# A two-layer decoder on eight cores: sums that wait for one clip instead of all, and eleven dummy matmuls instead of six

## The chip, the cores and the metric

The kernel runs on the 8 cores of one Trainium2 chip, four on each of its two dies, in one launch with no traffic between the cores. Four sequences are computed; two cores share one, and each of the two returns half of it. The metric is the device time of the slowest core in microseconds (us).

Each core has five engines with a queue of its own: TensorE (PE in the rows; PEld are its weight loads), VectorE (DVE), ScalarE (ACT), GpSimd (POOL) and SyncE (SP), which here issues the DMAs. A queue is worked off strictly in order, and an instruction can wait for semaphores, which the instructions of other engines raise.

## The reference

The input `x` is (4, 256, 128), the context (4, 256, 96). There are two layers, each with an attention, a cross attention and a mixture of experts, every one on the layer-normed stream and added to it:

```python
x = x + L0_attn(layernorm(x))        # stage A: windowed attention, 16 heads
x = x + L0_xattn(layernorm(x), ctx)  # stage B: cross attention, 8 heads
x = x + L0_ffn(layernorm(x))         # stage C: 16 experts, 2 chosen, and a shared one
x = x + L1_attn(layernorm(x))        # stage D: retention with decay and group norm
x = x + L1_xattn(layernorm(x), ctx)  # stage E: cross attention, 16 heads
x = x + L1_ffn(layernorm(x))         # stage F: 8 experts, 2 chosen
```

The change lies in stages E and F. Stage E:

```python
attn = clip(einsum('bhqd,bhkd->bhqk', q, k) * scale, -1e4, 1e4)
attn = softmax(attn)
x = einsum('bhqk,bhkd->bqhd', attn, v) @ Wo + bo
```

Stage F: `h = silu(xs @ w1) * (xs @ w3)` for each expert, with `xs` the token times its router weight, then `y = h @ w2`, summed over the experts.

## The kernel before

Stages A to D work on all 256 tokens of a sequence, E and F on the 128 tokens that the core returns. Everything is in float32 except the dummy matmuls. Each engine has a table of small steps, and one list, `PLAN` (lines 143 to 146 hold most of its part for E and F), gives the order: every engine walks through the same list and does those steps that it has. So the order of the names in the list is the order in each engine's queue, and an entry such as `F.busy.6.6` is a step with numbers. Waits are written in the steps; `due(name, stage, k)` is the count that a semaphore must have reached after `k` such steps of the stage.

Stage E handles its 16 heads in `PAIRS` = 4 pairs of blocks of the probabilities tile `pT` (128 x 1024 elements a pair):

- `s2` (`scores_exp`, TensorE, line 576) computes the transposed scores, in two rounds of two pairs each, after the queries were shifted by the row maxima (`mt`, line 554).
- `p` (`exponentials`, ScalarE, line 868) takes the exponential of one pair from PSUM into `pT`.
- `pc` (`clip`, VectorE, line 1071) clips one pair in place, which carries out the reference's clip.
- `den` (`cross_sums`) and `pv` (`cross_values`) are both done by `cross_part` on TensorE (line 589): for a pair, eight matmuls of 128 x 32 weights and 128 columns, four of which stand side by side in the four column groups of the array. Each float32 matmul shows as two records. `den` has ones as weights (`ones_e`) and collects the softmax sums in PSUM bank 1, `pv` has the values (`ve`) and collects the output in bank 0. All four pairs add into the same bank, and only the last raises the semaphore.
- `on` (`normalise`, VectorE): the reciprocal of the sums (`rden`, line 1083), then the output times it (`oT`, line 1087).
- `yi` and `y` (`residual_in`, `project_out`, TensorE, lines 627 to 635): residual and output projection.

The list has `E.pc E.den E.p E.pv` for each pair, so in TensorE's queue the sums and the values of a pair alternate. `cross_values` waits for the clip of its own pair, `due(ready, stage, k + 1)`.

Stage F has few tokens and many small steps: router logits (`lg`, line 678), gate and up projections (`gu`, line 692), routing on VectorE, `gw` (line 1174) which weighs gate and up, `th` on ScalarE, `tu` on GpSimd (line 447), `h` (`hF`, line 1153, VectorE). TensorE then turns the hidden values (`ht`, line 743), ScalarE copies them (`hTF`, line 895), and TensorE multiplies by the down weights (`z`, line 735). VectorE copies the result (`xo`, line 1180), and it is stored.

`busy` steps (`keep_busy`, line 475) are dummy matmuls on TensorE: bf16, 128 x 128 weights and 512 columns of a tile of zeros (`idle_in`), into a PSUM bank that is free at the time. `F.busy.6.6` is six of them into bank 6. They wait for nothing but the tile's first fill, and nothing reads their result.

Of the kernel before, what the change touches and what calls it, by code (L numbers as in the profile page):

```python
# [117 lines left out]
def due(name, stage, k=None):  # L118

    per = COUNTS[name]  # L120
    if stage == "E" and name in AHEAD:
        per = {"E": per["E"]}
    return sum(n for st, n in per.items() if st < stage) + (per[stage] if k is None else k)
# [5 lines left out]
for name in """  # L129
    B.clear B.clear A.busy.7.9 A.stats A.aggr A.stats A.aggr A.root A.root A.xn A.xn A.turn A.xnT A.busy.2.1 A.turn A.xnT1  # L130
    A.busy.2.1 A.bias A.qz A.qkv A.kz A.scores A.max A.max A.max A.vs B.kp B.kv E.kv A.exp A.share A.share A.share A.share A.share
    A.share B.lift B.lift A.turn_p A.pT A.pT A.pT A.o A.oT A.yi A.yi B.kz E.lift A.y A.y E.kp E.kz B.stats B.stats B.aggr B.busy.2.4
    B.root B.aggr B.root E.lift B.xn B.xn E.lift B.turn B.xnT B.turn B.xnT1 B.q E.lift B.rb B.rb B.busy.7.2 B.qzA B.qzV B.s1 B.s1
    B.mx E.kx B.s1 B.mx B.mt B.busy.6.2 B.qdA B.mx B.s2 B.p B.mx B.mt B.busy.4.1 B.qdV B.p B.s2 B.ks B.ks B.pv B.pv B.den B.den B.p
    B.ks B.on B.p B.on B.pv B.den B.den B.pv B.on B.clear B.yi B.yi B.y B.on C.stats B.sel C.aggr B.y C.busy.6.7 C.root C.stats
    C.aggr C.root C.xn C.xn C.turn C.xs C.xnT C.xs C.turn C.xnT1 C.lg C.route C.gu C.th C.gu C.busy.5.2 C.route C.pl C.gu C.th C.ga
    C.pick C.h C.pick C.pick C.weigh C.gu C.z C.th C.ga C.weigh C.h C.busy.5.2 C.gu C.cw3 C.cw3 C.cw3 C.cw3 C.cw3 C.th C.ga C.h C.gu
    C.th C.ga C.h C.th C.cwt C.cwT C.ga C.h C.gu C.cb C.cb C.ga C.h C.th C.gu C.cwh C.cwh C.z C.z C.cb C.ga C.th C.cwh C.z C.h C.cwh
    C.gu C.z C.ga C.th C.cb C.cwh C.z C.h C.cwh C.z C.ga C.cwh C.h C.z C.cwh C.z C.sum C.sum D.busy.1.8 D.stats D.aggr D.stats
    D.root D.aggr D.root D.xn D.xn D.turn D.xnT D.turn D.xnT1 D.qkv D.lift D.lift D.vp D.lift D.vs D.lift D.s1 D.lift D.s1 D.sm D.st  # L140
    D.stA D.sm0 D.ub D.mask D.mask D.mask D.ownx D.ownx D.o D.busy.3.2 D.o D.o D.o D.st2 D.o D.busy.3.3 D.st2 D.st2 D.st2 D.owno
    D.owno D.av D.busy.3.4 D.gv D.gv D.gv D.gr D.gv D.norm D.yi D.y E.busy.3.8 E.stats E.aggr E.root E.xn E.rb E.cen E.cen E.cen
    E.cen E.cen E.cen E.turn E.xnT E.q E.busy.3.2 E.qzA E.qzA E.s1 E.s1 E.mx E.s1 E.mx E.busy.3.2 E.cl E.mt E.busy.4.3 E.qdA E.s2
    E.mx E.p E.mx E.cl E.mt E.busy.1.2 E.qdV E.s2 E.p E.pc E.den E.p E.pv E.pc E.den E.pv E.p E.pc E.den E.pv E.pc E.den E.pv E.on
    E.on E.yi E.busy.4.1 E.y F.stats F.aggr F.root F.xnT F.lg F.gu F.gu F.route F.route F.pick F.pick F.nml F.pl F.pick F.pick
    F.weigh F.weigh F.gw F.gw F.tu F.th F.gw F.gw F.tu F.busy.6.6 F.h F.th F.ht F.h F.ht F.z F.hT F.z F.out F.hT
""".split():
    stage, step, *numbers = name.split(".")
    PLAN.append((stage, step, sum(p[:2] == (stage, step) for p in PLAN)))
    if step == "busy":  # L150
        BUSY[stage, PLAN[-1][2]] = [int(n) for n in numbers]
# [11 lines left out]
def bass_decoder_kernel(nc, x, ctxT, rows, wctx, packs, out):  # L163
    with ExitStack() as ctx:
# [5 lines left out]
        def sem(name, stage=None):  # L170

            if stage == "E" and name in AHEAD:
                name += "_ahead"
            if name not in sems:
                sems[name] = ctx.enter_context(nc.semaphore(name))
            return sems[name]
# [284 lines left out]
        def _(pe):  # L461
# [119 lines left out]
            def cross_part(stage, k, banks, lhs, name, added=False):  # L581

                pairs = PAIRS // COUNTS["o"][stage]
                slot = k % 2 if stage == "B" else k
                for t in range(1 if added else NT):
                    for c in range(QUADS):
                        n = 2 * k + c // 2
                        p = kS[:, n, c % 2 * P:(c % 2 + 1) * P] if added else pT[:, n, (2 * t + c % 2) * P:(2 * t + c % 2 + 1) * P]
                        last = mm(ps[32 * c:32 * c + 32, banks[stage][k // pairs], 0:P], lhs(HEADS[stage] // QUADS * c + slot, slot, t), p,  # L589
                                  start=(k % pairs == 0 and t == 0), stop=(k % pairs == pairs - 1 and t == (0 if added else NT - 1)),  # L590
                                  skip_group_check=True)
                if k % pairs == pairs - 1:
                    last.then_inc(sem(name), 1)

            def cross_sums(stage, k):

                if k == 0:
                    pe.wait_ge(sem("mx"), due("mx", stage))
                    pe.wait_ge(sem("qdV"), due("qdV", stage))
                    pe.wait_ge(sem("ones_set"), 32 // DB + 32 // DE)  # L600
                added = stage == "B" and k < PAIRS - 1
                if added:
                    pe.wait_ge(sem("ks"), due("ks", stage, k + 1))
                else:
                    ready = "p" if stage == "B" else "pc"
                    pe.wait_ge(sem(ready), due(ready, stage))
                cross_part(stage, k, SUM_BANK, lambda h, j, t: ones[stage][:, j, :], "den", added)

            def cross_values(stage, k):
# [194 lines left out]
            def head_average(stage, k):  # L804
                pe.wait_ge(sem("st2"), due("st2", "D"))
                mm(ps[:, 5, 0:3], W["d_avg"], st2[:, :], start=True, stop=True).then_inc(sem("av"), 1)

            todo = {"turn": turn, "busy": keep_busy, "kp": keys_project, "kv": values_project, "mt": shift_queries,
                    "s2": scores_exp, "pv": cross_values, "den": cross_sums, "yi": residual_in, "y": project_out, "lg": logits, "gu": gate_up, "ht": turn_hidden,
                    "z": down, "cwt": turn_weights, "cb": spread_weights, "st": retention_state, "av": head_average,  # L810
                    ("B", "q"): cross_queries, ("E", "q"): cross_queries,
# [587 lines left out]
```

## Time and profile before

| | |
|---|---|
| median of 3 timed runs | 100.66 us (100.43 to 101.97) |
| profiled execution, device time | 100.36 us |
| its slowest core (core 3), first to last instruction | 98.5 us |
| its fastest core (core 0) | 96.5 us |
| TensorE matmuls busy on core 3 | 81.8 us, 750 records |
| VectorE, ScalarE, GpSimd busy on core 3 | 59.6, 28.0, 19.0 us |

Times of the profile count from the start of a core's span. The device time of the profiled execution is 1.86 us above the span of its slowest core. The profile gives the granted clock of TensorE as a share of 2.4 GHz; it has the levels 1.00 (2.4 GHz) and 0.50 (1.2 GHz), and a value between is a mean over a stretch. Matmuls are pipelined and their ends are modelled, so distances are best read from start to start.

### The profile page before, as it was taken

To read this page: it belongs to the slowest core of one execution; us is meant where nothing else is said; L and a number is where in the kernel's file an instruction comes from. 1 tells how busy PE (TensorE), PEld (TensorE's weight loads), DVE (VectorE), ACT (ScalarE), POOL (GpSimd) and SP (SyncE) were. 2 spreads that over 40 slices of the span, in tenths; PEclk is the share of its full clock that TensorE was granted. 3 is DMA by queue.
4 is the path that set the end of the run, shared out by engine and by line. 5 is a ranking of instruction groups with operands and counts; after the bars stand their busy time and mean duration, and the time that the engine had idled before them with its cause. 6 is when DMAs were issued, how large, how long until landed. Compare 5 with 4: busy or idle time off the path is not lost.

```text
span 98.5 us, 1936 instructions; the slowest of 8 cores (96.5 to 98.5 us)
## 1 busy us (share of the span) xinstructions
PE 81.8 (83%) x750; PEld 54.4 (55%) x750; DVE 59.6 (61%) x177; ACT 28.0 (28%) x69; POOL 19.0 (19%) x43
## 2 busy tenths in 40 slices
PE   5969997878799879999996899978978609989390
PEld 1328883554597468858871725444335309966070
DVE  1343837379559748879666689756297750168801
ACT  5114654102675116241101151001204860011320
POOL 7432008940000400400004027022000000001500
PEclk9999999999999999999999999999999985999965
DMA  2979999910000000000000000000000000000000
GB/s 47 207 207 234 344 301 323 344 67 3 0 0 7 0 0 0 0 7 0 0 0 0 0 3 7 0 0 0 0 0 3 0 0 7 7 0 0 0 0 27
DMA packets 1673, 5.28 MB, mean 54 GB/s; under 512 B 320, under 2 KB 928, under 8 KB 1536
## 3 DMA queue, kind: packets, MB, share of 16 engines
q1 hardware_dynamic: 1664, 5.15, 17.9%
q8 instruction: 6, 0.10, 0.4%
q14 instruction: 3, 0.02, 0.1%
HBM read 5.09 MB, written 0.07 MB: 52 GB/s over the span
## 4 chain that ended last, share of the span: by engine, by line
PE 56%; DVE 20%; ACT 7%; issue 5%; POOL 5%; DMA 3%; DVEq 0%; POOLq 0%
PE ps L689 8%; PE ps L475 5%; PE ps L589 5%; PE ps L726 5%; ACT pT L868 4%; DMA first<-x_dram 3%; POOL rstd L399 3%; DVE rden L1083 3%; PE ps L573 2%; PE ps L535 2%; PE ps L576 2%; PE ps L538 2%; PE ps L797 2%; PE ps L775 2%; PE ps L735 2%
## 5 line engine op out<-in xcount | busy, mean ns | idle before, releaser
L475 PE MATMUL ps<-idle_in 128*128 128x512 bf16 x72 | 20.9, 411 | 1.2 <-DVE idle_in L1292 1.2
L399 POOL TENSOR_TENSOR rstd<-mv,neghalf 128x1 f32<-128x1 f32 x10 | 5.4, 551 | 52.1 <-DVE mv L982 52.0
L475 PEld LDWEIGHTS ps<-idle_in 128*128 128x128 bf16 x72 | 7.3, 106 | 8.1 <-issue 3.1
L689 PE MATMUL ps<-xnT,pack 128*128 128x256 f32 x36 | 9.0, 387 | 0.0
L868 ACT ACTIVATE pT<-ps 128x1024 f32<-128x1024 f32 x8 | 7.8, 1022 | 3.5 <-PE ps L573 1.9
L825 ACT COPY xnT<-ps 128x128 f32<-128x128 f32 x6 | 1.6, 266 | 23.0 <-PE ps L468 15.4
L689 PEld LDWEIGHTS ps<-xnT,pack 128*128 128x128 f32 x36 | 6.5, 190 | 1.2 <-issue 0.2
L887 ACT ACTIVATE th<-ps 128x256 f32<-128x256 f32 x9 | 3.5, 384 | 9.5 <-PE ps L689 9.1
L1059 DVE TENSOR_REDUCE shift_E<-ps 128x4 f32<-128x1024 f32 x4 | 4.7, 1219 | 2.0 <-PE ps L538 2.0
L589 PE MATMUL ps<-pT,ones_e 128*32 128x128 f32 x64 | 3.4, 345 | 2.8 <-DVE pT L1071 2.8
L1083 DVE RECIPROCAL rden<-ps 128x128 f32<-128x128 f32 x3 | 2.9, 950 | 4.8 <-PE ps L589 4.8
L1059 DVE TENSOR_REDUCE shift_B<-ps 128x4 f32<-128x1024 f32 x4 | 4.6, 1217 | 1.5 <-PE ps L535 1.5
L726 PE MATMUL ps<-pack,hT 128*128 128x128 f32 x36 | 5.1, 283 | 0.0
L726 PEld LDWEIGHTS ps<-pack,hT 128*128 128x128 f32 x36 | 4.7, 191 | 0.6 <-DVE hT L1159 0.2
L1142 DVE SCALAR_TENSOR_TENSOR ga<-th,ps 128x256 f32<-128x256 f32 x9 | 3.7, 415 | 2.0 <-ACT th L887 2.0
L589 PEld LDWEIGHTS ps<-pT,ones_e 128*32 128x32 f32 x64 | 2.4, 138 | 3.2 <-issue 3.2
L468 PE MATMUL ps<-first,xn 128*128 128x128 f32 x9 | 2.9, 322 | 1.3 <-DVE xn L986 1.3
L535 PE MATMUL ps<-kC_B,qC_B 32*128 32x256 f32 x32 | 3.1, 393 | 0.9 <-DVE shift_B L1059 0.6
L468 PEld LDWEIGHTS ps<-first,xn 128*128 128x128 f32 x9 | 1.2, 139 | 4.7 <-DVE xn L986 4.6
L1147 DVE SCALAR_TENSOR_TENSOR hT<-ga,ps 128x256 f32<-128x256 f32 x9 | 3.8, 417 | 0.1
L413 POOL TENSOR_SCALAR kE<-kC_E,pack 128x256 f32<-128x256 f32 x4 | 3.6, 924 | 0.4 <-ACT kC_E L843 0.4
L1229 DVE TENSOR_TENSOR scm<-ps,pack 128x1024 f32<-128x1024 f32 x3 | 3.5, 1217 | 0.4 <-PE ps L775 0.4
(195 smaller groups left out, 150.7 us busy)
## 6 DMA issues: line engine op xcount, KB each, us to landing
pack<-pack_dram SPq DMA_DIRECT2D x1, 1736.0 KB, 12.4
pack<-pack_dram SPq DMA_DIRECT2D x1, 897.0 KB, 14.1
pack<-pack_dram SPq DMA_DIRECT2D x1, 772.0 KB, 15.6
pack<-pack_dram SPq DMA_DIRECT2D x2, 192.0 KB, 10.5
rows_sb<-rows_dram SPq DMA_DIRECT2D x1, 320.0 KB, 6.1
wctx_sb<-wctx_dram SPq DMA_DIRECT2D x1, 288.0 KB, 5.0
pack<-pack_dram SPq DMA_DIRECT2D x1, 257.5 KB, 4.2
first<-x_dram SPq DMA_DIRECT2D x1, 192.0 KB, 3.3
```

Of the source, the lines that this page charges most:

```text
L399: G.tensor_tensor(rstd[:, k:k + 1], mv[:, k, 1:2], neghalf[:, 0:1], ALU.pow).then_inc(sem("rs"), 1)
L468: tr(ps[:, T_BANK[stage][k], 0:P], xn[:, k, :], ident).then_inc(sem(f"xt{k}"), 1)
L475: mm(ps[:, bank, :], idle_in[:, 0:P], idle_in[:, :], start=True, stop=True)
L535: last = mm(ps[:, S1_BANK["B"][r][g], T * SEQ:(T + 1) * SEQ], qC["B"][row_tile(g), T, r * P:(r + 1) * P], kC["B"][row_tile(g), T, :], star ...
L589: last = mm(ps[32 * c:32 * c + 32, banks[stage][k // pairs], 0:P], lhs(HEADS[stage] // QUADS * c + slot, slot, t), p, start=(k % pairs == ...
L689: last = mm(ps[:, k % 4, n * SEQ:(n + 1) * SEQ], lhs, xnT[:, :], start=True, stop=True)
L726: last = mm(ps[:, 7, t * DM:(t + 1) * DM], hT[:, k, t * P:(t + 1) * P], w, start=(k == 0 and t == 0), stop=(k == BLOCKS), skip_group_check ...
L868: A(pT[:, 2 * k:2 * k + 2, :], two_banks(*S2_BANK[stage][k]), ACT.Exp, scale=(DM // HEADS[stage]) ** -0.5).then_inc(sem("p"), 1)
L1059: V.tensor_reduce(o, scores, AX.X, ALU.max, negate=True).then_inc(sem("mx"), 1)
L1083: step_done(V.reciprocal(rden[:, u], ps[:, SUM_BANK[stage][u], 0:P]), "sums")
L1142: V.scalar_tensor_tensor(ga[:, k % 2], th[:, k % 3], 1.0, ps[:, k % 4, 0:SEQ], ALU.add, ALU.mult).then_inc(sem("ga"), 1)
L1147: V.scalar_tensor_tensor(hT[:, k], ga[:, k % 2], 0.5, ps[:, k % 4, SEQ:2 * SEQ], ALU.mult, ALU.mult).then_inc(sem("h"), 1)
```

## The change

There are two edits. In `cross_sums`, which serves stages B and E, the wait of step `k` in the branch that is not `added` asks for the count after `k + 1` steps instead of after all of the stage. In stage B this branch is only taken for the last pair, where both counts are the same, so only stage E changes. And the dummy matmuls of stage F are eleven instead of six.

```diff
@@ -143,7 +143,7 @@
-    F.weigh F.weigh F.gw F.gw F.tu F.th F.gw F.gw F.tu F.busy.6.6 F.h F.th F.ht F.h F.ht F.z F.hT F.z F.out F.hT
+    F.weigh F.weigh F.gw F.gw F.tu F.th F.gw F.gw F.tu F.busy.6.11 F.h F.th F.ht F.h F.ht F.z F.hT F.z F.out F.hT
@@ -603,7 +603,7 @@
                     pe.wait_ge(sem("ks"), due("ks", stage, k + 1))
                 else:
                     ready = "p" if stage == "B" else "pc"
-                    pe.wait_ge(sem(ready), due(ready, stage))
+                    pe.wait_ge(sem(ready), due(ready, stage, k + 1))
                 cross_part(stage, k, SUM_BANK, lambda h, j, t: ones[stage][:, j, :], "den", added)
```

The place of the first edit is this piece of TensorE's queue in stage E, from the second round of scores to the third pair's values. `pc` is the semaphore of the clips; the rows don't give the count waited for.

```order
L576 MATMUL ps<-qS_E,kC_E 128x256 [waits p,qdV,mx]
L576 MATMUL ps<-qS_E,kC_E 128x256 x7
L589 MATMUL ps<-pT,ones_e 32x128 [waits ones_set,pc,qdV,mx]
L589 MATMUL ps<-pT,ones_e 32x128 x7
L589 MATMUL ps<-pT,ve 32x128 [waits qdV,vs_ahead,mx,pc]
L589 MATMUL ps<-pT,ve 32x128 x7
L589 MATMUL ps<-pT,ones_e 32x128 [waits pc]
L589 MATMUL ps<-pT,ones_e 32x128 x7
L589 MATMUL ps<-pT,ve 32x128 [waits pc]
L589 MATMUL ps<-pT,ve 32x128 x7
```

These rows read the same in both kernels: nothing moves on any engine. Every row with `ones_e` waited for four clips and now waits for one, two, three and four.

The place of the second edit is TensorE's queue in stage F, between the gate and up projections (L692), the turning of the hidden values (L743) and the down projection (L735):

```order
 L678 MATMUL ps<-pack,xnT 128x8
 L692 MATMUL ps<-pack,xnT 128x256 x4
-L475 MATMUL ps<-idle_in 128x512 x6
+L475 MATMUL ps<-idle_in 128x512 x11
 L743 MATMUL ps<-first,hF 128x128 x4
 L735 MATMUL ps<-pack,hTF 128x128 x4
```

Five matmuls more stand ahead of the turning. The other engines' queues are the same row for row.

## Rows read from the trace of the kernel before

**Rows 1.** Cores: span and mean granted clock, the fastest and the slowest.

```profile
core 0: 96.5 us, clock 0.998
...
core 3: 98.5 us, clock 0.961
```

**Rows 2.** Chain of waits, core 3: start us, us, what.

```profile
78.32 1.95 ACT pT L868 x2
...
80.30 0.70 DVE pT L1071
...
81.14 4.66 PE ps L589 x112
...
85.82 0.97 DVE rden L1083
...
87.16 0.50 PE ps L634 x2
...
94.13 2.04 PE ps L735 x8
```

**Rows 3.** Order of time, core 3: start us, us, instructions; idle time before in brackets.

```profile
77.04 0.69 DVE L1071 TENSOR_SCALAR pT<-pT 128x1024 f32<-128x1024 f32 x1
...
77.15 1.15 PE L576 MATMUL ps<-qS_E,kC_E 32*128 32x256 f32 x16 [0.35 <-ACT pT L868]
...
79.38 0.69 DVE L1071 TENSOR_SCALAR pT<-pT 128x1024 f32<-128x1024 f32 x1 [0.73 <-ACT pT L868]
```

**Rows 4.** Busy time by stretch, core 3; at the end clock, DMA share, GB/s.

```profile
78.30:81.10 2.80, 0.00 (x0) 0.00 (x0) 1.74 (x3) 1.94 (x2) 0.00 (x0) 0.90 0.00 0
81.10:84.00 2.90, 2.86 (x56) 2.90 (x60) 0.00 (x0) 0.00 (x0) 0.00 (x0) 0.50 0.03 6
84.00:86.00 2.00, 2.00 (x80) 1.93 (x72) 0.18 (x1) 0.00 (x0) 0.00 (x0) 1.00 0.03 8
...
90.00:94.10 4.10, 2.35 (x12) 0.90 (x10) 3.00 (x8) 1.25 (x5) 1.41 (x2) 1.00 0.00 0
94.10:96.20 2.10, 2.03 (x8) 1.73 (x8) 0.00 (x1) 0.32 (x1) 0.00 (x0) 0.53 0.00 0
```

**Rows 5.** Order of time on TensorE, core 3, two groups at clock 1.00.

```profile
84.70 0.63 PE L589 MATMUL ps<-pT,ve 128*32 128x128 f32 x16
85.13 0.63 PE L589 MATMUL ps<-pT,ones_e 128*32 128x128 f32 x16
```

**Rows 6.** Order of time on TensorE, core 2, two groups at clock 0.50.

```profile
82.33 1.11 PE L589 MATMUL ps<-pT,ones_e 128*32 128x128 f32 x16
83.18 1.11 PE L589 MATMUL ps<-pT,ve 128*32 128x128 f32 x16
```

**Rows 7.** Order of time on TensorE, core 0, from the last values group.

```profile
84.06 0.63 PE L589 MATMUL ps<-pT,ve 128*32 128x128 f32 x13
85.11 0.41 PE L589 MATMUL ps<-pT,ve 128*32 128x128 f32 x3 [0.42 <-issue]
...
86.21 0.39 PE L634 MATMUL ps<-oT,wc 128*128 128x128 f32 x2
```

**Rows 8.** Order of time on VectorE, core 0, the reciprocal.

```profile
84.33 0.96 DVE L1083 RECIPROCAL rden<-ps 128x128 f32<-128x128 f32 x1 [3.47 <-PE ps L589]
```

**Rows 9.** Busy time by stretch, core 0; no DMA of the kernel's own is under way.

```profile
82.00:82.50 0.50, 0.50 (x28) 0.50 (x23) 0.00 (x0) 0.00 (x0) 0.00 (x0) 1.00 0.17 33
```

**Rows 10.** Chain of waits, core 0.

```profile
81.00 3.69 PE ps L589 x125
...
93.08 1.17 PE ps L735 x8
```

**Rows 11.** Order of time, core 3, the dummies and what follows them on TensorE.

```profile
90.12 1.46 PE L475 MATMUL ps<-idle_in 128*128 128x512 bf16 x6
...
93.22 0.77 PE L743 MATMUL ps<-first,hF 128*128 128x128 f32 x4 [1.64 <-DVE hF L1153]
```

**Rows 12.** Instructions on the tile pT, core 3: ns min/median/max, first and last start.

```profile
L868 ACT ACTIVATE pT<-ps x8: 1018/1024/1025, 25.4 to 79.2; 128x1024 f32<-128x1024 f32 x8
```

## The prediction

> **What bounds the kernel now.** I read the cores first, then the chain of waits of the slowest one, then the order of time around the two edits, and last the granted clock stretch by stretch.
>
> The cores say that the slowest, core 3, spans 98.5 us at a mean granted clock of 0.961 and that the fastest, core 0, spans 96.5 us at 0.998 [rows 1]. All cores run the same program, so a good part of these 2 us is clock, and a sum made on one core has to be held against another.
>
> The chain of core 3 runs, in the second cross attention, through the last two exponentials on ScalarE (78.32 to 80.27 us), the last clip on VectorE (80.30 to 81.00), then 4.66 us of sums and values on TensorE, and only then the reciprocal of the sums at 85.82 [rows 2]. The order of time shows why that TensorE piece is so long: the clip of the first pair starts at 77.04, the score matmuls of the second half end at 78.30 and the third clip starts at 79.38 [rows 3], yet no sum starts before 81.14. In the stretch from 78.30 to 81.10 TensorE has no matmul at all, while ScalarE and VectorE work [rows 4]. The first sum stands in TensorE's queue ahead of all seven groups behind it, and it waits for the fourth clip. So 2.8 us of TensorE are lost, and eight groups that could have been spread over the clips come in one block behind the last.
>
> The block also meets a lower clock: 0.50 on core 3 from 81.10 to 84.00 [rows 4]. A group of 16 matmul records takes 85.13 - 84.70 = 0.43 us at clock 1.00 [rows 5] and 83.18 - 82.33 = 0.85 us at the half clock of core 2 [rows 6]. Of the two levels these are 2.4 and 1.2 GHz. The fall comes after the stretch without matmuls, and the clock is back at 1.00 in the stretch from 84.00, when nothing but these groups had run [rows 4].
>
> **First edit: each sum waits for its own pair's clip.** No instruction is added or moved. What is queued behind the wait is the whole rest of TensorE's queue; who waits for it is the reciprocal, then everything after.
>
> The new times on core 3 follow from the old ones. The score matmuls end at 78.30; clip 0 ended at 77.73 and clip 1 before 79.38, so the first two pairs' four groups run from 78.30 to 78.30 + 4 x 0.43 = 80.0. Clip 2 ends at 79.38 + 0.69 = 80.07 [rows 3]; with the 0.14 us that lay between the last clip's end (81.00) and the first sum (81.14) [rows 2], pair 2 starts at 80.21 and its two groups end at 81.07. Pair 3's clip still ends at 81.00, so its sum starts at 81.14 as the first sum did, with nothing in its way. From that sum to the reciprocal there is 85.82 - 85.13 = 0.69 us at full clock [rows 2, 5]. The reciprocal starts at 81.83 instead of 85.82: **3.99 us less** on core 3. Core 0 held its clock throughout: its sums started at 81.00, took 3.69 us for 125 records [rows 10], and its reciprocal started at 84.33 [rows 8]; there the same step gives 84.33 - 81.00 - 0.69 = 2.64 us. So 2.6 us are six groups taken off the path, and the rest, 1.35 us on core 3, is the clock.
>
> This needs the clock to stay at 1.00. I take that it does: the 2.8 us without a matmul [rows 4] become gaps of 0.2 us at most, and groups of this very kind raised the clock on cores 2 and 3 [rows 5, 6].
>
> Does the overlap slow ScalarE or VectorE? The eight exponentials on the tile of probabilities take 1018 to 1025 ns [rows 12], and this takes in those of the first cross attention, where values already run between them. I cost it at nothing; whatever it costs would come on top twice at most, for the last two exponentials.
>
> A second cost comes from running fast. On core 0 TensorE stopped within the last values group: 13 records from 84.06, then "issue" idle time, the last three at 85.11, 4.11 us after the block began at 81.00 [rows 7, 10]. Nothing that the profile shows was awaited, and an instruction transfer had passed at 82.00 to 82.50 [rows 9]. I read it as the queue running out of instructions. In the new order the block starts at 78.30, so the same supply would let the last three records go at 78.30 + 4.11 = 82.41. The normalised output waits for the reciprocal too, which ends at 81.83 + 0.97 = 82.80 [rows 2], so that one is covered but for 0.1. But TensorE has the residual and a dummy matmul still to run: on core 0 the output projection came 86.21 - 85.11 = 1.10 us after the restart [rows 7], which gives 83.51, against 87.16 - 3.99 = 83.17 by the chain [rows 2]. So this costs 0.34 us at the most, and nothing if the supply starts earlier. I take the upper end, since core 0 is the only core that ran the whole block at full clock, and it stopped.
>
> The Trainium skill ("Runtime: NRT & Kernel Launch", Instruction fetch mechanics) states that the sequencer fetches the next block of instructions while it executes the current one, and that the cost is mostly hidden. The trace does not agree on core 0, where TensorE stood still for 0.42 us with "issue" as the cause. By the rule the sum below would be 0.34 us lower, 95.5 us.
>
> **Second edit: eleven dummies instead of six.** These stand behind the gate and up projections and ahead of the turning of the hidden values, which waits for VectorE. The six take 1.46 us from 90.12, so at most 0.243 us each; then TensorE is idle for 1.64 us until 93.22 [rows 11]. Five more take at most 1.22 us, within that idle time: nothing, with 0.42 us to spare. The first edit moves all of this together, so the cover stays. If the cover is gone because the clock is at half, eleven take up to 11 x 0.486 = 5.35 us, until 95.47, or 2.25 us late.
>
> What they can bring is the clock of the end. On core 3 it was 1.00 from 90.00 to 94.10 and 0.53 from 94.10 to 96.20 [rows 4], and the eight records of the last projection took 2.04 us [rows 2], where core 0 needed 1.17 us [rows 10]. The fall follows the idle time of 1.64 us, of which 0.42 is left. **0.87 us less** on core 3, nothing on a core that held its clock. The first edit also moves the tail by 4 us against whatever the clock goes by, so that either edit may get the credit.
>
> **The sum**, on core 3: 98.5 - 3.99 - 0.87 + 0.34 = 93.98 us. The profiled execution took 100.36 us, 1.86 more than this span: 95.84 us, say **95.8**. Core 0, by its own rows, goes to 96.5 - 2.64 less what the stop cost it, under 93.9, so core 3 stays a fair slowest core. The median of the three timed runs, 100.66, lies 0.30 above the profiled one; part of that is likely clock, which the change takes away, so I don't add it. Against the median this is 4.8% less, well over the 2% that a measurement of this kernel can tell from no change.
>
> **Rivals.**
>
> *The clock still falls in the new block.* For it: it fell in the present block on core 3 [rows 4], and the reason may be something other than the idle stretch. Against it: there is no idle stretch left. Pair 2 would take 80.21 + 2 x 0.85 = 81.91, the last sum 0.85 and the way from there to the reciprocal 0.69 - 0.43 = 0.26 more, 83.02 instead of 81.83: 1.2 us, so 97.0 us; with a half clock in the last projection as well, 97.9.
>
> *The clock still falls in the tail only.* The dummies end early and the hidden values' turning is short. This gives 95.8 + 0.87 = 96.7 us if it meets the slowest core.
>
> *The change does not do what it says*, because something else holds the first sum. It also waits for the maxima and the shifted queries, but these lie before the score matmuls that precede it. Only the tail would gain: 99.5 us.
>
> *Slower.* The one mechanism is the dummies at half clock. They stand in the queue ahead of work on the path, and cost 2.25 us where the clock is at half when they start. If the clock fell around 78 us and stayed down, the sums would go 78.30 + 6 x 0.85 = 83.40, then 0.85 + 0.26 to the reciprocal at 84.51, only 1.3 us less than now, and with 2.25 us lost at the dummies the time is 100.36 - 1.3 + 2.25 = 101.3 us or more. It decides from the point where a dummy takes more than (0.243 x 6 + 1.64) / 11 = 0.28 us. Against it: all rows up to 94.10 on core 3 after its rise show 1.00 [rows 4].
>
> **How the numbers follow.** Forecast, both edits as costed: 0.80, from 95.2 (no stop of the queue, the 0.1 or 0.2 us by which cores differ) to 96.3 (0.30 of the median added, 0.2 for overlap). Clock falls in the tail only: 0.07, 96.7. Clock falls in the block: 0.07, 97.0 to 97.9. Nothing from the sums: 0.04, 99.5. Slower: 0.02, 101.3. The range reaches from 95.1 to 97.2, over the forecast, the tail case and half of the block case. Faster by over 2% (below 98.65) are the first three, 0.94; within 2%: 0.04; slower: 0.02.
>
> **What would show it.** In the profile after: sums starting near 78.3 us, three waits of TensorE on clips of 0.2 us or less, the reciprocal at about 81.8; a granted clock of 1.00 in all of the last 20 us on nearly all cores, and mean clocks near 0.99; the spans of the cores within some 0.6 us; a possible "issue" idle time on TensorE in the last values group on most cores; eleven dummies ending about 0.4 us before the first hidden value is ready; the last projection at 1.17 us. The prediction is wrong if the block still meets a half clock, if the queue stops for longer than on core 0, or if exponentials or clips lengthen under the matmuls.

## The result and the profile after

| | before | after |
|---|---|---|
| median of the timed runs, same chip | 100.55 us (100.26 to 101.97, 4 runs) | 95.60 us (95.44 to 95.77, 4 runs) |
| profiled execution, device time | 100.36 us | 95.47 us |
| spans of the cores | 96.5 to 98.5 us | 93.0 to 93.6 us |
| mean granted clock of the cores | 0.961 to 0.998 | 0.999 to 1.000 |

The ratio is 0.9524, 95% interval 0.9491 to 0.9558: faster. An execution in which cores of one die ran at a mean clock of only 0.81 to 0.84, or whose time lay over 1.5% above the fastest of its kernel, counts in no ratio here and in no measurement below; the 101.97 us above is one, and without it the median before is 100.43 us.

The profiled execution is again 1.87 us above its slowest span, so the whole difference lies within the cores. The cores, against [rows 1]:

```profile
core 0: 93.2 us, clock 1.000
...
core 3: 93.6 us, clock 1.000
```

The reader is to see two things: the spans are shorter, and they have drawn together, because no core loses its clock any more.

The order of time of core 3 after, around the sums, answers to [rows 2, 3, 5]:

```profile
76.81 1.15 PE L576 MATMUL ps<-qS_E,kC_E 32*128 32x256 f32 x16 [0.35 <-ACT pT L868]
...
77.89 0.65 PE L589 MATMUL ps<-pT,ones_e 128*32 128x128 f32 x16
77.98 1.94 ACT L868 ACTIVATE pT<-ps 128x1024 f32<-128x1024 f32 x2 [0.40 <-PE ps L576]
...
79.79 0.38 PEld L589 LDWEIGHTS ps<-pT,ones_e 128*32 128x32 f32 x16 [0.22 <-DVE pT L1071]
79.79 0.64 PE L589 MATMUL ps<-pT,ones_e 128*32 128x128 f32 x16
79.95 0.69 DVE L1071 TENSOR_SCALAR pT<-pT 128x1024 f32<-128x1024 f32 x1 [0.22 <-ACT pT L868]
...
80.25 0.62 PE L589 MATMUL ps<-pT,ve 128*32 128x128 f32 x16
...
80.71 0.64 PE L589 MATMUL ps<-pT,ones_e 128*32 128x128 f32 x16
...
81.42 0.96 DVE L1083 RECIPROCAL rden<-ps 128x128 f32<-128x128 f32 x1 [0.77 <-PE ps L589]
```

The first sum starts 1.08 us after the start of the second round of scores, beside the last two exponentials, where TensorE had nothing to do before [rows 4]. Where nothing is waited for, the groups start 0.43 to 0.46 us apart. Only the third pair still has to wait noticeably for its clip, its weight loads standing idle for 0.22 us, and the fourth sum follows its clip (79.95 + 0.69 = 80.64) at 80.71.

The granted clock over the same stretches, and over the tail, core 3 after (columns as in [rows 4]):

```profile
77.90:79.70 1.80, 1.80 (x68) 1.67 (x64) 1.07 (x2) 1.72 (x2) 0.00 (x0) 1.00 0.03 9
79.70:81.40 1.70, 1.70 (x67) 1.51 (x61) 0.73 (x2) 0.22 (x1) 0.00 (x0) 1.00 0.00 0
81.40:86.00 4.60, 4.13 (x36) 3.17 (x27) 3.17 (x13) 0.71 (x3) 0.55 (x1) 1.00 0.00 0
86.00:90.00 4.00, 3.30 (x17) 1.36 (x15) 2.90 (x8) 1.28 (x4) 1.41 (x2) 1.00 0.00 0
90.00:91.20 1.20, 1.15 (x8) 0.95 (x8) 0.02 (x1) 0.27 (x1) 0.00 (x0) 1.00 0.05 14
```

And the end of core 3's queue, against [rows 11] and the last row of [rows 2]:

```profile
85.97 2.54 PE L475 MATMUL ps<-idle_in 128*128 128x512 bf16 x11
...
89.08 0.77 PE L743 MATMUL ps<-first,hF 128*128 128x128 f32 x4 [0.57 <-DVE hF L1153]
...
89.99 1.16 PE L735 MATMUL ps<-pack,hTF 128*128 128x128 f32 x8
91.18 0.29 DVE L1180 COPY xo<-ps 128x128 f32<-128x128 f32 x1 [1.83 <-PE ps L735]
```

The idle time ahead of the turning has gone from 1.64 to 0.57 us, and the last projection takes 1.16 us, where it took 2.04.

Where the 4.9 us of core 3 went, from three distances in its traces. From the last pair of exponentials to the reciprocal: 85.82 - 78.32 = 7.50 before, 81.42 - 77.98 = 3.44 after, 4.06 less. From the reciprocal to the copy of the result, which started at 96.20 before: 96.20 - 85.82 = 10.38, and 91.18 - 81.42 = 9.76, 0.62 less. The exponentials themselves came 0.34 us earlier, which has nothing to do with the change: over the cores they start between 77.84 and 78.32 us before and between 77.76 and 78.30 us after, and core 3 was the latest before and is not after.

### The profile page after: what moved, and what is told of

It reads as the page before. It is cut to its first block, busy times and chain, and to the rows that moved or that the text cites. A ratio compares the mean times of both kernels' runs of the same rounds, so it can differ in the third digit from the quotient of the medians.

```text
span 93.6 us, 1946 instructions; the slowest of 8 cores (93.0 to 93.6 us)
## 1 busy us (share of the span) xinstructions
PE 81.3 (87%) x755; PEld 53.4 (57%) x755; DVE 59.6 (64%) x177; ACT 27.9 (30%) x69; POOL 19.0 (20%) x43
## 4 chain that ended last, share of the span: by engine, by line
PE 62%; DVE 18%; ACT 7%; issue 5%; POOL 4%; DVEq 0%; POOLq 0%
PE ps L475 10%; PE ps L689 9%; PE ps L726 5%; PE ps L589 5%; POOL rstd L399 3%; PE ps L573 3%; PE ps L535 2%; PE ps L538 2%; PE ps L576 2%; PE ps L797 2%; ACT pT L868 2%; DVE rden L1083 2%; PE ps L468 2%; PE ps L635 2%; PE ps L548 1%
## 5 line engine op out<-in xcount | busy, mean ns | idle before, releaser
L475 PE MATMUL ps<-idle_in 128*128 128x512 bf16 x77 | 22.5, 416 | 1.2 <-DVE idle_in L1292 1.2
L976 DVE BATCH_NORM_STATS2 stats<-ps 128x6 f32<-128x128 f32 x6 | 1.7, 297 | 3.2 <-PE ps L635 3.1
L538 PE MATMUL ps<-kE,qC_E 32*128 32x512 f32 x16 | 3.1, 624 | 0.6 <-DVE shift_E L1059 0.6
L1071 DVE TENSOR_SCALAR pT<-pT 128x1024 f32<-128x1024 f32 x4 | 2.8, 694 | 1.3 <-ACT pT L868 1.2
L1159 DVE TENSOR_TENSOR hT<-hT,ps 128x256 f32<-128x256 f32 x8 | 3.3, 418 | 0.5 <-PE ps L714 0.4
```

What stands on the lines that cost most here:

```text
L475: mm(ps[:, bank, :], idle_in[:, 0:P], idle_in[:, :], start=True, stop=True)
L538: last = mm(ps[:, S1_BANK["E"][r][g], :], qC["E"][row_tile(g), r, :], kE[row_tile(g), r].rearrange("p a n -> p (a n)"), start=True, stop=True)
```

## The experiments

Each kernel was compared with the kernel before on its own chip; the first four share one chip, the next four another, the last two a third. Where a rival or a size is in question, kernels of one chip are set against each other.

**The sums alone.** The first edit, with six dummies.

```diff
-    ... F.gw F.gw F.tu F.busy.6.11 F.h
+    ... F.gw F.gw F.tu F.busy.6.6 F.h      (from the changed kernel)
```

> The changed sums alone, with the six dummies of before. Theory A (the sums bring nearly all, and the tail still pays for its idle time of 1.64 us): the reciprocal starts near 81.4 us as in the changed kernel, the granted clock falls to half ahead of the last projection on some cores, the slowest core is 0.3 to 0.9 us longer than with eleven dummies, 95.9 to 96.5 us. Theory B (the tail moved by 4 us holds its clock anyway, the five dummies do nothing): within 0.2 us of the changed kernel, 95.6 us, and the last projection at 1.17 us on all cores.

Measured: 96.23 us (95.87 to 96.81), ratio 0.9554, interval 0.9518 to 0.9590. The reciprocal starts at 81.1 to 81.7 us on all cores. In the profiled execution core 3 shows what the six dummies leave of the clock:

```profile
89.69 1.78 PE L735 MATMUL ps<-pack,hTF 128*128 128x128 f32 x8
```

That is 0.62 us more than 1.16, on a core whose mean clock was 0.980; five of the eight cores kept 1.16 us. Theory A holds: the sums bring nearly all, and the clock still falls in the tail of some cores. How much this costs the kernel is known only roughly. The changed kernel was timed on other chips: its 95.60 us are 0.6 us less, but by the ratios, each to the kernel before on its own chip (0.9554 here, 0.9524 and 0.9533 there), it is 0.2 to 0.3 us, and the intervals overlap. (The slowest core of the profiled execution, which took 96.81 us, was core 7, with its clock at 1.000 and a late store.)

**The dummies alone.** The second edit on the kernel before.

```diff
-    ... F.gw F.gw F.tu F.busy.6.6 F.h      (from the kernel before)
+    ... F.gw F.gw F.tu F.busy.6.11 F.h
```

> Eleven dummies in the last stage, the sums wait for all clips as before. Theory A: only the clock of the last projection changes, 2.04 us become 1.17 us on the cores where it fell; the slowest core is 0.5 to 0.9 us shorter, 99.7 to 100.1 us; the block of sums still meets a half clock. Theory B: no change within 0.2 us of before.

Measured: four executions of 99.46 to 100.94 us, median 99.96, against 100.61: 0.65 us less. The ratio is 0.9900, interval 0.9869 to 0.9930, which would be 1.0 us (0.7 to 1.3). Theory A holds in sign, and 0.65 lies within its 0.5 to 0.9 us; the four executions lie too far apart to fix the size. The last projection is at 1.16 us on all eight cores. The profiled execution was the longest of the four, and its slowest core, core 5 with 99.0 us, owed its place to the block of sums:

```profile
81.10:87.00 5.90, 5.89 (x112) 5.90 (x116) 0.00 (x0) 0.00 (x0) 0.00 (x0) 0.50 0.02 6
91.50:95.50 4.00, 3.37 (x17) 1.38 (x14) 2.99 (x8) 1.19 (x4) 1.41 (x2) 1.00 0.00 0
```

The clock falls at another point of the work on every core. A core that loses most in the block need not lose anything in the tail: core 2 before the change spanned 98.3 us with a last projection of 1.16 us. Without its 0.87 us core 3 would have come down to 97.6, and the maximum only to the 98.3 us of core 2, so what one core gains in the tail is not what the maximum over eight cores gains.

**The gap filled, the order left.** The sums wait for all four clips, but twelve dummies stand in the gap ahead of them, in bank 0, which is free there.

```diff
-    E.mx E.p E.mx E.cl E.mt E.busy.1.2 E.qdV E.s2 E.p E.pc E.den ...      (from the kernel before)
+    E.mx E.p E.mx E.cl E.mt E.busy.1.2 E.qdV E.s2 E.busy.0.12 E.p E.pc E.den ...
```

> The sums wait for all clips as before, but twelve dummies stand between the second round of scores and the first sum (12 x 0.216 = 2.6 us in the idle 2.8 us). It tells the clock's part from the part of the moved groups. Theory A (about a third of the gain is clock): the block of eight groups runs at clock 1.00 on all cores and takes 3.3 to 3.7 us instead of 4.7 to 5.9; 1.35 us less on the slowest core, 99.0 us. Theory B (the clock falls for another reason than the idle stretch): the block still takes 4.7 us and more, 100.4 us.

Measured: 98.78 us (98.51 to 98.81) against 100.61, ratio 0.9820, interval 0.9799 to 0.9840. The stretches of core 3 in this run, gap and block:

```profile
77.50:80.40 2.90, 2.79 (x16) 1.09 (x12) 1.84 (x3) 1.94 (x2) 0.00 (x0) 1.00 0.00 0
80.40:83.80 3.40, 3.37 (x117) 3.16 (x121) 0.04 (x1) 0.00 (x0) 0.00 (x0) 1.00 0.02 5
```

Same wait, same order, the same groups, and the block runs at clock 1.00: from the first sum (80.43) to the reciprocal (83.76) 3.33 us, where it was 4.68 on core 3. All eight cores have 3.32 or 3.33 us and a clock of 1.00 in the block. So the half clock of the block came from the idle stretch. It did not follow every time: core 0 before went through the same gap and kept its clock. The time is 1.8 us less, more than the 1.35 us of core 3, since other cores had lost more. Core 2 before took 5.94 us against these 3.33, 2.6 us lost:

```profile
80.65 1.08 PE L589 MATMUL ps<-pT,ones_e 128*32 128x128 f32 x16 [2.83 <-DVE pT L1071]
...
86.59 0.96 DVE L1083 RECIPROCAL rden<-ps 128x128 f32<-128x128 f32 x1 [6.08 <-PE ps L589]
```

**No dummies in the tail.**

```diff
-    ... F.gw F.gw F.tu F.busy.6.11 F.h     (from the changed kernel)
+    ... F.gw F.gw F.tu F.busy.6.0 F.h
```

> The changed sums, no dummy in the last stage. Theory A (dummies hold the clock of the tail): the clock falls on nearly all cores before the hidden values are turned, so the turning and the last projection run at half: 0.87 + about 0.2 us more than the changed kernel, 96.5 to 96.8 us. Theory B: no effect, 95.6 us.

Measured: 96.72 us (96.53 to 96.90), ratio 0.9608, interval 0.9582 to 0.9634: some 0.5 us more than six dummies on the same chip. Against eleven, on other chips, it is 1.1 us more by the medians and 0.8 by the ratios. Core 2 of the profiled execution, 95.0 us, in the stretch before the hidden values are ready and the one after:

```profile
85.00:89.40 4.40, 1.45 (x7) 0.94 (x5) 3.73 (x14) 1.28 (x4) 1.66 (x3) 1.00 0.00 0
89.40:92.70 3.30, 3.16 (x12) 2.49 (x12) 0.27 (x1) 0.77 (x2) 0.00 (x0) 0.50 0.00 0
```

Turning and projection are both at half there. Only one core kept its clock at 1.000 throughout, and on the seven others the last projection took 1.28 to 2.07 us. The turning was slowed on three of them only (cores 2, 6 and 7), so theory A holds, but the fall came later on most cores than it said.

**The changed kernel again,** as the mate of the next three.

> The changed kernel once more, as the mate of the three below on the same chip: 95.4 to 95.8 us, all cores at clock 0.98 or more, the queue of TensorE stopping in the last values group on none to three cores.

Measured: 95.60 us (95.45 to 95.75, 6 runs) against 100.31, ratio 0.9533, interval 0.9503 to 0.9563. The queue of TensorE stopped in the last values group on core 4 alone.

**Sixteen dummies.**

```diff
-    ... F.gw F.gw F.tu F.busy.6.11 F.h     (from the changed kernel)
+    ... F.gw F.gw F.tu F.busy.6.16 F.h
```

> The changed kernel with sixteen dummies in the last stage. Theory A (the dummies are hidden only as far as the idle time of the queue reaches): the eleven start 0.216 us apart from 85.97, so they free TensorE at about 88.35, 0.73 before the turning of the hidden values at 89.08; five more take 1.08, so the turning starts 0.35 us later on every core and the time is 95.6 + 0.35 = 95.95 us; by the idle time as the profile models it (0.57) it is 0.5 us, 96.1. Theory B (VectorE's values come late enough to hide them): no change.

Measured: 95.80 us (95.63 to 95.97) against 95.60 for its mate. Core 7:

```profile
86.04 3.62 PE L475 MATMUL ps<-idle_in 128*128 128x512 bf16 x16
88.23 1.19 DVE L1153 SCALAR_TENSOR_TENSOR hF<-th,tuF 128x256 f32<-128x256 f32 x2 [0.32 <-POOL tuF L447]
...
89.49 0.60 PE L743 MATMUL ps<-first,hF 128*128 128x128 f32 x4
```

There is no idle time ahead of the turning any more. From the reciprocal (81.74) to the copy of the result (91.54) are 9.80 us against 9.51 on cores of the changed kernel whose queue did not stop, 0.29 more. So the cover ends where start-to-start distances put it, and a dummy past it costs its own time. The median moved by 0.20 only, so 0.35 was somewhat too much.

**Both clocks held, the order left.** The gap filled as above, and eleven dummies in the tail.

> The sums wait for all clips, twelve dummies fill the gap ahead of them, and eleven dummies in the last stage: the kernel before with its clock held up in both places and nothing else. Theory A (what is left of the change is then the six groups taken off the path, 2.64 us): 95.6 + 2.64 = 98.2 us, and clock near 1.00 on all cores. Theory B (the split into clock and order is not additive): 0.5 us or more away from it.

Measured: 98.23 us (98.05 to 98.50, 6 runs), against 95.60 of its mate: 2.63 us. Against the kernel before, ratio 0.9799, interval 0.9768 to 0.9831. So on this chip the change divides into 100.31 - 98.23 = 2.1 us of clock and 2.6 us of groups taken off the path. That the two make up the whole is so by construction; what the run tests is that the second part, measured with the clock held on both sides, is the 2.64 us worked out from core 0. Theory A holds. Against the filled gap with six dummies (ratio 0.9820, on another chip) the eleven bring 0.2 us here.

**No dummy ahead of the projection.**

```diff
-    E.on E.yi E.busy.4.1 E.y F.stats ...      (from the changed kernel)
+    E.on E.yi E.y F.stats ...
```

> The changed kernel without the one dummy that stands between the residual and the output projection of the second cross attention. Where the queue stops in the last values group, the projection waited for this dummy (83.12 instead of about 82.86 us on core 3), so a stopped core gains 0.2 us. Theory A (the stopped core is the slowest): 0.1 to 0.2 us faster than the changed kernel, 95.4 us. Theory B (it is mostly not, or the clock needs this dummy): within 0.1 us, or slower.

Measured: 95.61 us against 95.60: no difference. No core's queue stopped in the profiled execution, so the run can't say what a stopped core would gain; it does say that the clock doesn't need this dummy, and that the stop seldom decides.

**A product moved from GpSimd to VectorE.** The trace of the changed kernel pointed to the next item of the tail. The two hidden values are one instruction each, and the view of that line gives their shortest and longest time in ns:

```profile
L1153 DVE SCALAR_TENSOR_TENSOR hF<-th,tuF x2: 411/632/853, 88.2 to 88.9; 128x256 f32<-128x256 f32 x2
```

The first takes 0.85 us, while GpSimd works on the second product of gate and up; the second takes 0.41 alone. GpSimd's two products end at 87.33 + 1.41 = 88.74 us:

```profile
87.33 1.41 POOL L447 TENSOR_TENSOR tuF<-sgF,suF 128x256 f32<-128x256 f32 x2 [2.40 <-DVE suF L1174]
...
88.17 1.19 DVE L1153 SCALAR_TENSOR_TENSOR hF<-th,tuF 128x256 f32<-128x256 f32 x2 [0.32 <-POOL tuF L447]
```

The edit, without the semaphore counts, the entry in VectorE's table and the wait of the second hidden value, which is now for the product on VectorE:

```diff
-    ... F.gw F.gw F.tu F.busy.6.11 F.h        (from the changed kernel)
+    ... F.gw F.gw F.tv F.busy.6.11 F.h
+            ...
+            def gate_times_up(stage, k):       # on VectorE
+                dve.wait_ge(sem("sg"), due("sg", "F"))
+                dve.wait_ge(sem("su"), due("su", "F"))
+                step_done(V.tensor_tensor(tuF[:, 1], sgF[:, 1], suF[:, 1], ALU.mult), "times")
```

> The changed kernel, with the second of the two gate-times-up products moved from GpSimd to VectorE, where it follows the four weighings. In the trace of the changed kernel VectorE sits idle for 0.32 us ahead of the first hidden value (88.17), which then takes 0.85 us while GpSimd works on the second product, against 0.41 us for the second hidden value alone. Theory A (GpSimd's product slows VectorE's): the first hidden value starts 0.1 to 0.3 us later but takes 0.41, so it is ready some 0.2 to 0.3 us earlier, the last projection starts as much earlier, and the time is 95.3 us. Theory B (VectorE's product is itself slowed by GpSimd's first one): the gain is used up, 95.6 us or up to 0.3 us slower.

Measured: 95.20, 95.28 and 95.40 us, ratio to the kernel before 0.9489, interval 0.9457 to 0.9520. The slowest core of the profiled execution, 7:

```profile
87.33 0.73 POOL L448 TENSOR_TENSOR tuF<-sgF,suF 128x256 f32<-128x256 f32 x1 [2.40 <-DVE suF L1178]
...
87.95 0.42 DVE L1185 TENSOR_TENSOR tuF<-sgF,suF 128x256 f32<-128x256 f32 x1
88.29 0.75 DVE L1157 SCALAR_TENSOR_TENSOR hF<-th,tuF 128x256 f32<-128x256 f32 x2
88.77 0.54 PEld L744 LDWEIGHTS ps<-first,hF 128*128 128x128 f32 x4 [0.75 <-DVE hF L1157]
```

Both hidden values together now take 0.75 us, where they took 1.19. Theory A holds. From the reciprocal (81.68) to the copy (90.88) are 9.20 us on this core and on the seven others within 0.01, against 9.51 in the changed kernel: 0.31 us less. The traces show the gain on every core; the times agree in sign (0.2 us less than the changed kernel on this chip, three executions against two), but the interval overlaps that of the changed kernel.

**The changed kernel a third time.**

> The changed kernel as the mate of the run beside it on the same chip: 95.4 to 95.8 us.

Measured: 95.43 and 95.55 us. The profiled execution shows no stop of the queue; on cores 1, 4 and 5 the last values group was stretched to 0.91 to 0.96 us, and from the reciprocal to the copy all eight cores took 9.50 or 9.51 us.

## Why the prediction was right, step by step

**The first sum starts at the second round of scores.** Right. It starts 1.08 us after the start of the scores, where 1.15 was taken (78.30 - 77.15).

**3.99 us less to the reciprocal on core 3, of which 2.64 are moved groups and 1.35 clock.** Right. Measured in distance 4.06. The 0.07 more is the step from the last clip to its sum: 0.07 us (80.64 to 80.71) instead of the 0.14 taken from a queue that had stood idle. The division was tested: 2.63 us for the moved groups, between the kernel with both clocks held and the changed one. For the kernel the clock's part of the block was larger, 1.8 us, since the slowest core before was not always one like core 3.

**The clock stays at 1.00 because the idle stretch is gone.** Right, and the filled gap shows the cause: dummies in the gap do the same with the old order. The rival, a fall for another reason, fell with it. The prediction also says that such groups raised the clock on core 2; [rows 6] shows them at half clock only, but its trace bears it out, with the clock at 0.50 from 85.50 to 86.00 us and at 0.97 from 86.00 to 86.90, while nothing but these groups ran.

**No cost on ScalarE and VectorE.** Right. The exponentials after, beside sums and values in both cross attentions, against [rows 12]:

```profile
L868 ACT ACTIVATE pT<-ps x8: 1018/1022/1027, 25.1 to 78.9; 128x1024 f32<-128x1024 f32 x8
L1071 DVE TENSOR_SCALAR pT<-pT x4: 694/694/695, 76.7 to 80.0; 128x1024 f32<-128x1024 f32 x4
```

**TensorE's queue stops, 0.34 us.** Half right. It did stop, at the thirteenth record of the last values group on core 3, and at the same record in the order of before on core 0 [rows 7]:

```profile
81.17 0.61 PE L589 MATMUL ps<-pT,ve 128*32 128x128 f32 x13
...
82.02 0.41 PE L589 MATMUL ps<-pT,ve 128*32 128x128 f32 x3 [0.24 <-issue]
```

It restarted 82.02 - 77.89 = 4.13 us after the block's start, where 4.11 was taken. It cost 9.76 - 9.51 = 0.25 us. But I put it on every core at full clock, and the profile has idle time there on one of eight here, on one and on none in the two repeats, and on none in the kernel without the dummy; on cores 4 and 7 the group was only stretched (to 0.94 and 0.92 us from 0.62), which cost nothing. The slowest core was one that stopped, by 0.1 us over core 6, which did not; so the term was mis-sized by about 0.2 us of the time. The Trainium skill ("Runtime: NRT & Kernel Launch", Instruction fetch mechanics) states that the fetch of the next instructions is mostly hidden; by that rule the sum was 95.5 us, nearer to the measured 95.6 than my 95.8. The traces agree with it on most cores and not on the few that stopped.

What the stop is, is still an inference, but the runs say more than the prediction did: it has a fixed place among the instructions. With the twelve dummies ahead of the block it comes exactly twelve matmuls earlier, after the first record of the last values group instead of after the thirteenth, on all five cores that stopped in the two kernels with the gap filled. Core 0 of the first of them:

```profile
83.84 0.27 PE L589 MATMUL ps<-pT,ve 128*32 128x128 f32 x1
84.51 0.64 PE L589 MATMUL ps<-pT,ve 128*32 128x128 f32 x15 [0.40 <-issue]
```

Here the restart comes 84.51 - 80.79 = 3.72 us after the first sum, so the 4.11 us was not a fixed time from the block's start. A place that moves with the number of instructions ahead of it fits a queue that is refilled in blocks, and the transfer of [rows 9]; a wait on another engine's data would have stayed with its group.

**Five more dummies cost nothing.** Right: 0.57 us of idle time is left, and sixteen dummies, which exceed it, cost 0.29 us on a core.

**0.87 us less in the last projection of core 3.** Right for that core (2.04 to 1.16). For the kernel the term was too large wherever another core was close behind: the dummies alone brought 0.65 us by the medians, and after the first edit they brought 0.6 us by the medians and 0.2 to 0.3 by the ratios, across chips.

**The sum.** 95.8 us forecast, 95.6 measured, the profiled execution 95.47 against 95.84. On core 3 the span is 93.98 - 93.6 = 0.38 us under the forecast: 0.09 from the stop (0.34 charged, 0.25 found), 0.07 from above and 0.34 from the exponentials that came earlier, less 0.1 us in the store. The largest of these stands in no step of the prediction, so that the number came this close on the core that was again the slowest is in part luck; the distances above are the better test of the mechanism. Of the rivals, none came about: no half clock in block or tail, and the dummies never met one.

## What to carry to other kernels

A wait for the whole of a stage where the step's own part would do costs twice: the work behind it piles up on the path, and the idle queue ahead of it lets TensorE's clock fall, so that the pile is then worked off at half the clock, for part or all of it. Both parts can be read before the change: the pile from groups times their distance at full clock, the clock from a core of the same execution that kept it. When several cores decide, an item worth 0.87 us on one core can be worth less to the kernel, as another core that did not lose it is close behind: in the profiled execution before it would have been 0.2 us.

## What the runs showed of the hardware

Matmuls on a tile of zeros hold the granted clock: with twelve of them, 2.76 us, in the gap, it was 1.00 in gap and block on all eight cores of the profiled execution, where seven of eight met the half clock without them. TensorE can stand still with nothing awaited that the profile shows: in a block of 256 matmul and weight-load records that runs in 3.5 to 3.9 us at clock 1.00, it stopped for 0.17 to 0.48 us ("issue") on none to three of eight cores, always at the same place among its instructions, and on none where the block met the half clock. And a VectorE operation on two operands of SBUF took 0.85 us beside a GpSimd one and 0.41 us alone.
